# Two Q projections two quarters earlier, the output bias in other GpSimd quarters, and more dummy matrix products while the pipeline fills

**Profile.** How to read it: one execution, slowest core, us unless ns; L and a number is a source line. 1 busy time by engine, 2 the same in 40 slices (tenths; PEclk the granted TensorE clock), 3 DMA queues, 4 the chain that set the end, 5 groups by cost and what they waited for, 6 DMA issues and landing times.

```text
span 262.1 us, 6284 instructions
## 1 busy us (share of the span) xinstructions
PE 239.0 (91%) x2388; PEld 222.9 (85%) x2388; DVE 189.9 (72%) x369; ACT 149.9 (57%) x294; POOL 133.1 (51%) x222
## 2 busy tenths in 40 slices
PE   6989799888787999999999999999799899999990
PEld 6889698888587999999999999899698789999980
DVE  5597779979946675869794979597969848753516
ACT  3764658438626657675767575657356556335430
POOL 6516587596773658366846385537435615020000
PEclk9999999999959999999999999999999999999998
DMA  6699329414401331233133311332100010010111
GB/s 204 189 324 241 79 71 235 124 27 138 127 18 60 100 91 39 63 94 94 40 100 91 96 43 58 93 79 62 42 3 4 2 43 0 3 41 0 44 40 40
DMA packets 22410, 21.24 MB, mean 81 GB/s; under 512 B 3046, under 2 KB 22118, under 8 KB 22374
## 3 DMA queue, kind: packets, MB, share of 16 engines
q1 hardware_dynamic: 22329, 20.82, 28.0%
q10 hardware_dynamic: 51, 0.01, 0.0%
HBM read 7.47 MB, written 2.10 MB: 37 GB/s over the span
## 4 chain that ended last, share of the span: by engine, by line
PE 69%; DVE 17%; DMA 3%; issue 3%; SPq 3%; ACT 3%; POOL 1%; POOLq 0%; DVEq 0%; ACTq 0%
PE p_y L941 18%; PE p_mm L830 5%; PE p_g L830 5%; PE p_g L831 5%; PE p_g L832 5%; PE p_mm L831 5%; PE p_mm L832 5%; PE p_s L873 4%; PE p_st L902 4%; DVE row_max L716 3%; PE p_t L839 2%; DVE qk_rest L758 2%; SPq L348 2%; PE p_o L1052 2%; DMA Q<-parts 2%
## 5 line engine op out<-in xcount | busy, mean ns | idle before, releaser
L941 PE MATMUL p_y<-w_proj_raw,h_act 128*128 128x256 f32 x240 | 58.9, 385 | 0.0
L423 POOL TENSOR_TENSOR prob<-prob 128x512 f16<-128x512 f32 x32 | 37.0, 1155 | 41.6 <-ACT prob L503 41.6
L716 DVE TENSOR_REDUCE row_max<-p_s 128x4 f32<-128x512 f32 x52 | 35.6, 685 | 30.7 <-PE p_s L873 28.6
L941 PEld LDWEIGHTS p_y<-w_proj_raw,h_act 128*128 128x128 f32 x240 | 43.3, 191 | 4.5
L503 ACT ACTIVATE prob<-p_st 128x512 f32<-128x512 f32 x64 | 38.1, 596 | 14.4 <-PE p_st L902 9.9
L830 PE MATMUL p_g<-x_hi,w_fc_hi 128*128 128x256 f32 x128 | 39.4, 308 | 0.0
L831 PE MATMUL p_g<-x_lo,w_fc_hi 128*128 128x256 f32 x128 | 36.2, 283 | 0.0
L832 PE MATMUL p_g<-x_hi,w_fc_lo 128*128 128x256 f32 x128 | 36.2, 283 | 0.0
L543 ACT ACTIVATE h_act<-p_g 128x512 f32<-128x512 f32 x32 | 19.0, 595 | 29.1 <-PE p_g L832 29.1
L787 DVE TENSOR_TENSOR prob<-prob 128x512 f16<-128x512 f32 x32 | 27.2, 850 | 0.0
L830 PEld LDWEIGHTS p_g<-x_hi,w_fc_hi 128*128 128x128 f32 x128 | 24.4, 190 | 0.3
(11 more groups left out here) (132 smaller groups left out, 627.6 us busy)
## 6 DMA issues: line engine op xcount, KB each, us to landing
K<-parts SPq DMA_DIRECT2D x42, 128.0 KB, 2.4
Q<-parts SPq DMA_DIRECT2D x42, 128.0 KB, 2.4
ctx_raw<-ctx_t SPq DMA_DIRECT2D x8, 256.0 KB, 2.5
out<-X SPq DMA_DIRECT2D x7, 256.0 KB, 2.1
X<-x SPq DMA_DIRECT2D x1, 1024.0 KB, 8.8
w_fc_raw<-wfc_t SPq DMA_DIRECT2D x1, 1024.0 KB, 10.7
w_proj_raw<-wproj_t SPq DMA_DIRECT2D x1, 1024.0 KB, 9.6
X<-x SPq DMA_DIRECT2D x2, 256.0 KB, 3.8
```

The lines of the kernel that those rows point to most:

```text
L423: nc.gpsimd.tensor_tensor(prob_lo[:, i % PB, :], prob[:, i % PB, :], prob_hi[:, i % PB, :], ALU.subtract).then_inc(plo_pool_done, 1)
L716: nc.vector.tensor_reduce(row_max[:, n % 3, HQ * q:HQ * (q + 1)], scores(i), AX.X, ALU.max).then_inc(max_done, 1)
L941: return nc.tensor.matmul(y_bank(g, k), h_act[:, buf, j, S * k:S * (k + 1)], W_raw["proj"][:, 2 * i + j, :], start=2 * i + j == 0 and (k = ...
```

**Timings so far.**

| what | before |
|---|---|
| time, median of 2 runs | 263.73 us (262.74 to 264.73) |
| time of the profiled execution | 263.92 us |
| its span | 262.1 us |
| TensorE matmul busy | 239.0 us (91%) |
| VectorE busy | 189.9 us (72%) |
| ScalarE busy | 149.9 us (57%) |
| GpSimd busy | 133.1 us (51%) |
| mean granted TensorE clock | 0.983 |

**Reference program.**

```python
n = layernorm(x)                                  # over the last axis, eps 1e-5
Q = heads(n @ w_q.T + b_q)                        # queries from x, keys and values from ctx
K = heads(ctx @ w_k.T + b_k)
V = heads(ctx @ w_v.T + b_v)
x = x + heads_back(softmax(Q @ K.T / sqrt(16)) @ V) @ w_o.T + b_o
h = square(relu(layernorm(x) @ W_fc.T))
y = h @ W_proj.T
mem = 0; spikes = 0
for step in range(5):
    mem = 0.9 * mem + y - (mem > 1)
    spikes += (mem > 1)
x = x + spikes / 5
```

**Patch.** The Q products of groups 2 and 3 move two quarters ahead (3 to 1, 11 to 9), with their splits and their stacking DMAs. The transposes of group 2's normalised input move from quarter 0 to quarter -1. GpSimd's sum of `X` and `b_o` moves from 3, 11, 19, 27, ... to 6, 14, 18, 26, ... The dummy products were 8 in 12 of the quarters 0 to 17. They become 12 or 24 in each of the 18: 12 in the ten quarters 1, 2, 4, 6, 8, 9, 10, 12, 14 and 16, which hold a Q, K, V or output projection or the transposes of an input, 24 in the other eight, and 32 more in quarter 0 ahead of its first transposed scores. They stand at the end of the quarter, except in quarters 1, 5, 9, 13 and 17, where they stand where they stood.

```diff
-    WARM_UP, WARM = 56, 8
+    WARM_UP, WARM, WARM_LIGHT, WARM_ROWS = 56, 12, 24, 32
@@
-    LEAD_NORM, LEAD_XT, LEAD_V = [0, -5, -4], [0, -5, -4], [0, 2]
-    LEAD_QK, LEAD_V_C = [[0, 0], [0, 1]], [-2, 2]
+    LEAD_NORM, LEAD_XT, LEAD_V = [0, -5, -4], [0, -5, -3], [0, 2]
+    LEAD_XB = [-3, -3] + [1] * (G - 2)
+    LEAD_QK, LEAD_V_C = [[0, 0, 2, 2], [0, 1]], [-2, 2]
@@ GpSimd
-                g = group_at(u, T_XB)
+                g = lead_at(u, T_XB, LEAD_XB)
@@ TensorE
+            def keep_warm(u):
+
+                loaded = any(lead_at(u, t, lead) is not None for t, lead in zip((*T_QK, T_V, T_XT), (*LEAD_QK, LEAD_V, LEAD_XT)))
+                loaded = loaded or batch_at(u, T_OP) is not None
+                warm(WARM if loaded else WARM_LIGHT)
+
@@ transposed scores
+                    if i == 0:
+                        warm(WARM_ROWS)
                     if q == 0:
                         pe.wait_ge(mrow_in, 16 * (n + 1))
@@ ahead of the scores
-                g = quarter_at(u, T_S1)
-                g = None if g is None else g // GQ
-                if g and u < T_G[0] and not any(group_at(u, t) is not None for t in (*T_QK, T_V)):
-                    warm(WARM)
+                if 0 <= u < T_G[0] and u % NQ == 1:
+                    keep_warm(u)
                 if not T_AHEAD <= u < T_G[0]:
                     scores_step(u)
@@ end of the quarter
+                if 0 <= u < T_G[0] and u % NQ != 1:
+                    keep_warm(u)
```

**Outcome.** Slower: a run takes 2.4% more time than it did.

| | before | after |
|---|---|---|
| time, median | 262.53 us (259.34 to 264.73, 10 runs) | 268.1 us (267.78 to 268.38, 11 runs) |
| ratio to before, 95% interval | | 1.0242 (1.021 to 1.0274) |
| profiled execution, its span | 263.92 us, 262.1 us | 267.80 us, 266.0 us |
| TensorE matmul busy | 239.0 us (91%) | 249.0 us (94%) |
| mean granted TensorE clock | 0.983 | 0.997 |

The change is slower by 2.4%. The ratios and their intervals are taken over fast runs alone (those near the fastest of their kernel), the medians over all runs. With more runs the median of before is 1.2 us lower than the two runs shown ahead of the prediction.

The account below looks back on a forecast made before the run. TensorE was taken to bound the kernel in quarters 0 to 17; 11.3 us of added dummies less 9.4 us of gaps and clock plus 1.1 us of later start gave +3.0 us: 266.5 us, between 261.5 and 270.0 us.

Parts of the forecast that it names:

- the forecast's main term: Quarters 0 to 7, with 0.9 us idle on TensorE: nearly all of their share of 11.3 us of dummies is added time.
- Added dummies, 11.3 us: Quarters 0 to 17 on TensorE: 216 more dummies at 0.0525 us each, 11.3 us on the engine that is the limit.
- The later start of quarter 0, 1.5 us: First transposed scores at about 31 us instead of 29.5 us, as transposes ahead of the 32 dummies need the normalised input.
- Gaps and clock, 9.4 us back: TensorE from 29.5 to 78.9 us: using every gap returns 6.1 us of idle time and about 3.3 us of clock.
- That the waits for the Q stacks vanish: Q of groups 2 and 3 lands before its scores, so waits such as 1.94 us ahead of 73.09 us vanish.
- That filled gaps keep it up: With gaps filled TensorE's clock should stay up, so the 5.8 us at half clock from 73.1 us become 2.9 us.
- The sum of `X` and `b_o` on GpSimd: The bias sum on GpSimd is off the path and counts as nothing.

**Why the prediction was right on the direction and the cause, and short on the size.**

The forecast was 266.5 us, between 261.5 and 270.0 us, slower by 3.0 us; the kernel took 268.1 us against 262.53 us, 5.6 us more. The forecast leaned to a change within 2% (chance 0.77); what came, slower by over 2%, had 0.18.

**The main cause.** The dummy products added in quarters 0 to 7, with the 32 ahead of them, stand on TensorE where it has next to no idle time. That they would be added time there was the forecast's main term, and it held: with the dummies of quarters 0 to 7 and the 32 alone the kernel took 267.51 us, with those of quarters 8 to 17 alone 262.63 us, with none 261.93 us. In quarters 0 to 7, TensorE was busy 21.18 of 22.07 us before and 26.10 of 26.10 us after.

**Where the time went.** The filling quarters can be added up stage by stage from the two traces. Quarters 0 to 7 held 40 dummies and now hold 144 (the 32 apart): 104 more are 5.5 us, less 0.9 us of idle time and the 0.4 us of the transposes that left, 4.2 us; they took 4.0 us more. Quarters 8 to 17 held 56 and now hold 168: 112 more are 5.9 us, less 4.2 us of idle time and 3.3 us of clock, -1.6 us; they took 1.7 us less.

**Added dummies, 11.3 us.** Right: 24 took 1.26 us, 0.0525 us each as counted on from the eight of before, and 216 more were made.

**The later start of quarter 0, 1.5 us.** Right, with its mechanism: the transposes of group 2's input wait 1.16 us for ScalarE's normalising, the 32 dummies stand behind them, and the first transposed scores start at 31.13 us instead of 29.54 us. Taking the 32 out gave 1.5 us back (266.6 us). It takes both: with the new dummies but the transposes in their old place, the 32 fitted the wait that stood there, and the first transposed scores started at 29.33 us.

**Gaps and clock, 9.4 us back.** This term was too large. It took every gap as usable. After the change 0.94 us of TensorE's 25.86 us in quarters 8 to 17 are still idle, so 5.1 of 6.1 us of idle time came back, and with the 3.3 us of clock 8.4 us in all. The sum is then 11.3 - 8.4 + 1.2 = 4.1 us (the last term is the 1.6 us of the start less the 0.4 us of the transposes that left quarter 0), and the spans of the two traces differ by 3.9 us.

**The level of before.** The rest of the miss lies here. The gain by the clock was read from one execution of 263.92 us, near the top of the kernel's range; its runs go from 259.34 to 264.73 us, those of after from 267.78 to 268.38 us. So the medians differ by 5.6 us where the two traces differ by 3.9 us. Not every run of before loses the same time to the clock: of the 32 runs of before beside the experiments, the five with a mean granted clock of 0.993 took 259.99 to 261.58 us, the five with 0.983, as in the traced execution, 263.75 to 264.22 us, and the three with 0.977 took 265.52 to 266.19 us. Their median clock is 0.987, so the dummies had less to buy back on the median than in that trace. Where the clock falls in a faster run is not shown: no trace of one was taken.

**That the waits for the Q stacks vanish.** They did, but the forecast counted this as time gained by the moves, and alone they gained nothing: with the moves and the old dummies the kernel took 264.3 us against 262.96 us. With the waits for the stacks gone, TensorE waited up to 2.0 us for an exponential that stood in ScalarE's queue behind the splits of K and the normalising of the next group. The wait of 1.97 us stands also in the traces without dummies and with those of quarters 0 to 7 alone. With the new dummies it is 0.30 us, since TensorE comes later to it. There the moves take quarters 8 to 17 from 28.47 to 25.86 us in the traces, and put the start of quarter 0 from 29.33 to 31.13 us. Whether that leaves a gain is open: the medians are 269.32 us with the new dummies alone and 268.1 us with the moves, but the ratios to before, 1.0249 and 1.0242, do not differ beyond their intervals. The trace of the moves alone is of the longest of its ten runs, so its clock losses are not the usual ones.

**The clock.** That filled gaps keep it up was right for the change as a whole: 0.50, the lower of its two levels (1.2 GHz), in the 5.8 us from 73.1 us before, and 1.00 (2.4 GHz) from quarter 0 to quarter 18 after. It was not the dummies alone: with Q in its old place a wait of 2.1 us remained and the clock was 0.59 in the 2 us behind it. Holding it up was worth little: without any dummies the clock was 0.56 for 10 us, and yet quarters 8 to 17 took 26.02 us, against 25.87 us at 1.00 with 168 dummies, which are 8.8 us of work themselves (168 of 0.0525 us). The busy times bear this out. Without dummies TensorE was busy 20.86 of 26.00 us at a clock of 0.80, so about 5.2 us of that were lost to the clock; 20.86 less 5.2 plus 8.8 is 24.5 us, and with the 168 dummies it was busy 24.56 of 26.00 us. What the clock costs is thus not what dummies win, since they have to be paid from the same engine.

The Trainium skill, "TensorE: Matmul & The Clock Gate", section "HAM oscillation — how this bites in real kernels", says that a long enough wait for data between bursts of products sends the clock back to half and that the next burst starts slow; the trace of before agrees, with 0.50 right behind a wait of 1.94 us for a DMA. The same page puts the loss, in "Terms", at the throttled time times the share of pulses held back, which gives an estimate of 2.9 us for those 5.8 us; the trace agrees, as eight dummies took 0.80 us there (75.73 to 76.53 us) and 0.42 us at 1.00.

The sum of `X` and `b_o` on GpSimd was taken as off the path, and after quarter 18, where most of it runs, the two traces take 182.95 and 182.94 us; it was not tried alone.

**What to carry to other kernels.**

Count dummy products that hold a clock up as work of the engine, stretch by stretch: where the engine has no idle time, they are added time, and where it has, count what is left of the clock's gain once they are paid. Here 168 of them in quarters 8 to 17, where TensorE without dummies was busy 20.86 of 26.00 us, cost 0.7 us by the medians (2 us by the ratios), and 176 of them up to quarter 7, where it was busy 19.10 of 21.00 us, cost 5.6 us. When a wait is taken away, look up what comes due next: the waits of 1.52 and 1.94 us for the stacks gave way to one of 1.97 us for ScalarE and one of 1.41 us for the attention output.

**What the runs showed of the hardware.**

The granted clock can be at half while TensorE is busy without a break: in the kernel without dummies it was 0.50 from 62 to 66 us, in which the engine was busy all 4.00 us, after a wait of 1.97 us for an exponential. I had read a fall of the clock as a sign of slack to fill; in that stretch the products only took longer, and quarters 8 to 17 took 26.02 us, about as long as with the clock held up by dummies (25.87 us).
